# Expert routing rebuilt: keys from turned logits, shared search rounds, slots by expert, unrolled loops

**Profiler page.** How to read it: one execution, slowest core, us unless ns; L and a number is a source line. 1 busy time by engine, 2 the same in 40 slices (tenths; PEclk the granted TensorE clock), 3 DMA queues, 4 the chain that set the end, 5 groups by cost and what they waited for, 6 DMA issues and landing times. The chain is left out here.

```text
span 1103.8 us, 26900 instructions
## 1 busy us (share of the span) xinstructions
PE 859.1 (78%) x9657; PEld 681.3 (62%) x9657; DVE 703.9 (64%) x2042; ACT 477.9 (43%) x1194; POOL 442.0 (40%) x626
## 2 busy tenths in 40 slices
PE   5899999999999999999999999711113987777700
PEld 4777777777777777777777777510113665565500
DVE  4577777777777777777777776336775553333236
ACT  0455655555655556556565565300000433223117
POOL 3433333333433433333334331000003588888757
PEclk8999999999999999999999998755555999888955
DMA  6000020020020020020000000046000143333365
GB/s 231 1 8 11 12 63 12 12 63 12 9 66 12 9 66 12 8 67 12 9 12 10 11 12 9 11 128 214 0 0 18 30 79 62 62 59 60 37 198 220
DMA packets 55663, 53.18 MB, mean 48 GB/s; under 512 B 18815, under 2 KB 50496, under 8 KB 55288
## 3 DMA queue, kind: packets, MB, share of 16 engines
q1 hardware_dynamic: 44280, 43.17, 12.9%
q0 software_dynamic: 11264, 8.40, 5.7%
HBM read 35.58 MB, written 21.50 MB: 52 GB/s over the span
## 5 line engine op out<-in xcount | busy, mean ns | idle before, releaser
L484 ACT ACTIVATE pT<-ring 85x680 f32<-85x680 f32 x256 | 187.4, 732 | 262.9 <-PE ring L351 262.2
L607 DVE TENSOR_REDUCE mp<-ring 85x4 f32<-85x676 f32 x256 | 218.8, 855 | 36.5 <-PE ring L346 35.4
L346 PE MATMUL ring<-ks,qs 32*85 32x170 f32 x2048 | 209.9, 321 | 12.2 <-DVE mp L607 5.1
L351 PE MATMUL ring<-qs,ks 32*85 32x170 f32 x2048 | 212.4, 324 | 1.4 <-ACT pT L484 0.8
L346 PEld LDWEIGHTS ring<-ks,qs 32*85 32x85 f32 x2048 | 134.4, 148 | 71.3 <-DVE mp L607 39.7
L279 POOL TENSOR_TENSOR gx<-xz,tokpack 128x169 f32<-128x169 f32 x320 | 161.5, 530 | 7.2 <-DMA tokpack<-in_tokpack 7.2
L351 PEld LDWEIGHTS ring<-qs,ks 32*85 32x85 f32 x2048 | 135.8, 150 | 3.1 <-ACT pT L484 1.7
L285 POOL TENSOR_TENSOR sq<-yT 128x170 f32<-128x170 f32 x64 | 30.0, 469 | 238.5 <-DVE yT L678 238.5
L941 POOL DMA_INDIRECT xg<-h_rows,idx x64 | 64.9, 1014 | 141.3 <-issue 132.7
L370 PE MATMUL bank<-gx,tokpack 128*128 128x170 f32 x640 | 118.4, 317 | 0.0
L961 POOL DMA_INDIRECT acc_rows<-yw,sidx x64 | 101.0, 1578 | 23.0 <-issue 18.3
(11 more groups left out here) (191 smaller groups left out, 1606.2 us busy)
## 6 DMA issues: line engine op xcount, KB each, us to landing
xz<-in_xz SPq DMA_DIRECT2D x64, 182.5 KB, 3.5
acc_rows<-h_rows SPq DMA_DIRECT2D x1, 5408.0 KB, 19.9
w<-in_W SPq DMA_DIRECT2D x16, 256.0 KB, 3.4
fin<-acc_rows SPq DMA_DIRECT2D x4, 896.0 KB, 9.2
out_tokens<-fin SPq DMA_DIRECT2D x4, 896.0 KB, 3.6
h_rows<-h SPq DMA_DIRECT2D x64, 42.5 KB
h_rows<-h SPq DMA_DIRECT2D x64, 42.0 KB
tokpack<-in_tokpack SPq DMA_DIRECT2D x1, 1165.0 KB, 7.7
```

What stands on the lines that cost most here:

```text
L346: plain = mm(ring[0:HT, u, t * TP:t * TP + TP], qs[rows, (r + 3) % 4, G, half(t)], ks[rows, (r + 3) % 4, G, :], start=True, stop=True)
L351: turned = mm(ring[0:HT, 2 + u, t * TP:t * TP + TP], ks[rows, (r + 2) % 4, G, half(t)], qs[rows, (r + 2) % 4, G, :], start=True, stop=True)
L484: activation(pT[:, r % 2, G, h:h + 2].rearrange("p h t c -> p h (t c)"), ring[0:HT, 2:4, 0:2 * TP], ACT.Exp).then_inc(s_e, 1)
L607: V.tensor_reduce(mp[:, :, G, at:at + 33:32].rearrange("p t h -> p h t"), ring[0:HT, 0:2, 0:2 * TP].rearrange("p h (t c) -> p h t c", t=2) ...
```

**Timings so far.**

| | us |
|---|---|
| median of 3 executions | 1104.63 (1102.54 to 1105.92) |
| the profiled execution, its own time | 1105.58 |
| its span | 1103.8 |
| busy in the span: PE, PEld, DVE, ACT, POOL | 859.1, 681.3, 703.9, 477.9, 442.0 |
| gather issues of GpSimd, 64, mean of one | 1.014 |
| last scatter's landing begins (chain of waits) | 1058.81 |
| threshold known to first gather begins (chain of waits) | 818.5 to 844.9 |

**Task.**

```python
logits = x_flat @ Wr                      # 10816 x 8
probs = softmax(logits, axis=0)           # over all tokens, for each expert
vals, idx = top_k(probs.T, 1024)          # 8 experts x 1024 tokens
selected = x_flat[idx]
h = gelu(einsum("ecd,edf->ecf", selected, W1) + b1[:, None, :])
out_e = einsum("ecf,efd->ecd", h, W2) + b2[:, None, :]
output = zeros_like(x_flat).at[idx.reshape(-1)].add((vals[..., None] * out_e).reshape(-1, 128))
result = layernorm(x_flat + output)
```

**Patch.** The tower keeps each group's logits on the chip, turns them on TensorE (85 x 128 to 128 x 85) and maps their bits to 16-bit halves whose order is that of the logits; a partition now belongs to expert p mod 8, and a row has 680 keys. The last column of half the rows is set to zero. The search works on these keys in sixteen rounds: VectorE counts two candidates with the subtraction inside the count, ScalarE the third by a sum of signs, and one selection gives the next base. The search's constants are loaded at the program's start. The softmax is made of operations placed between the rounds, on VectorE, ScalarE and GpSimd; its DRAM round trip is gone. Expert 0's choice, ranks, offsets and slots are made first, those of the others behind it, and the indices of expert 1 before the first unit. One-hots come in halves, and a gather waits for its half of the indices. All loops of this block but the weight loads' are unrolled, and the copy of the token rows is waited for only before the first scatter. The core of the diff:

```diff
+        def keys_turned():
+            turn(b4[:, 2 * (E + NEXP):2 * (E + NEXP) + HT], lgk[:], ident[0:HT, 0:HT]).then_inc(s_kt, 1)
...
+                if r == 0 and L:
+                    pe.wait_ge(s_lk, q)
+                    keys_turned()
...
+        def keys_copied(g):
+            dve.wait_ge(s_kt, g + 1)
+            V.tensor_copy(kf[:], b4[:, 2 * (E + NEXP):2 * (E + NEXP) + HT]).then_inc(s_kc, 1)
+        def keys_mapped(g):
+            dve.wait_ge(s_kc, g + 1)
+            V.tensor_scalar(km[:].bitcast(I32), kf[:].bitcast(I32), 31, -2 ** 31, ALU.arith_shift_right,
+                            ALU.bitwise_or).then_inc(s_km, 1)
+            dve.wait_ge(s_km, g + 1)
+            V.tensor_tensor(kf[:].bitcast(I32), kf[:].bitcast(I32), km[:].bitcast(I32), ALU.bitwise_xor).then_inc(s_kx, 1)
+            dve.wait_ge(s_kx, g + 1)
+            V.tensor_copy(key[:, :, g * HT:(g + 1) * HT],
+                          kf[:].bitcast(U16).rearrange("p (n k) -> p k n", k=2)).then_inc(s_ky, 1)
...
+            if last and r == 0 and L:
+                keys_mapped(q - 1)
+            if last and r == UN - 1:
+                dve.wait_ge(s_h2, L + 1)
+                w(dve, s_kt, q)
+                V.tensor_copy(lgk[:].rearrange("p (r t c) -> p r t c", t=2, c=NEXP), h2[:, :, :, E:E + NEXP]).then_inc(s_lk, 1)
...
+        keys_copied(NG - 1)
+        keys_mapped(NG - 1)
+        dve.wait_ge(s_ky, NG)
+        pads = key[:, :, HT - 1:NKEY:HT]
+        V.tensor_scalar(pads, pads, col[:, 11:12], None, ALU.mult)
...
-        body(-1, 1)
-        for p in range(2):
-            body(0, p)
-        with eng.Fori(1, NEXP // 2 - 1) as q:
-            for p in range(2):
-                body(q, p)
-        for p in range(2):
-            body(NEXP // 2 - 1, p)
-        body(NEXP // 2, 0)
+        for e in range(-1, NEXP + 1):
+            body(e // 2, e % 2)
...
-        sp.wait_ge(s_ex, 1)
-        sp.dma_start(e_dram.rearrange("e (p t) -> p e t", p=R), pr[:]).then_inc(s_est, 16)
-        sp.wait_ge(s_est, 16)
-        sp.dma_start(pe_[:], e_dram.rearrange("e (c m) -> (e c) m", c=16)).then_inc(s_eld, 16)
...
+        pool.wait_ge(s_l, 16)
+        G.tensor_copy(lr[:], lrow[:].rearrange("p (t e) -> p e t", e=NEXP)).then_inc(s_lr, 1)
+        pool.wait_ge(s_mb, 1)
+        G.tensor_tensor(pr[:], lr[:], over(mb), ALU.subtract).then_inc(s_sh, 1)
+        pool.wait_ge(s_cs, 16 * len(first_consts))
+        G.tensor_copy(tab3[:, :, 2 * R], rowbase[:, 0:1].to_broadcast([R, NEXP]))
+        pool.wait_ge(s_tc, 1)
+        G.tensor_tensor(tab3[:, :, R:2 * R], pr[:], over(rtot), ALU.mult).then_inc(s_prob, 1)
...
+                    if (e, u) == (0, 1):
+                        pool.wait_ge(s_copy, 16)
...
+        def totals(m):
+            pe.wait_ge(s_ca, m + 1 + (m >= HALF_ROUNDS))
+            mm(bI[0][:, 3:4], blk, half_keys, start=True, stop=False)
+            mm(bI[0][:, 3:4], blkh, cnts[:], start=False, stop=True)
+            pe.wait_ge(s_cnt, m + 1)
+            mm(bI[0][:, 0:3], blk, cnt[:], start=True, stop=True).then_inc(s_sum, 1)
+        def offsets(a, b):
+            n = b - a
+            pe.wait_ge(s_nn, 1 + (a > 0))
+            mm(bX[0:R, 32:32 + 2 * n].rearrange("p (k e) -> p k e", k=2), tri[:], nn[:, :, a:b], start=True, stop=True)
+            mm(bX[0:R, 64:64 + n], ones[0:R, :], nn[:, 0, a:b], start=True, stop=True).then_inc(s_off, 1)
...
+                if (e, u) == (-1, 1):
+                    pe.wait_ge(s_cols, 1)
+                    offsets(1, NEXP)
+                    for k in range(4):
+                        tables(1, k)
+                    pe.wait_ge(s_cols, 2)
...
+        def signs_counted(row, keys, n):
+            activation(nb[:], steps[:, row, 0:1], ACT.Identity, bias=steps[:, row, 6:7], scale=-1.0).then_inc(s_nb, 1)
+            act.wait_ge(s_nb, n + 1)
+            activation(sg[:], keys, ACT.Sign, bias=nb[:], accum_out=cnts[:]).then_inc(s_ca, 1)
+        for m in range(ROUNDS):
+            w(act, s_base, m)
+            if m < HALF_ROUNDS:
+                signs_counted(m, key[:, 1, :], m)
+            else:
+                if m == HALF_ROUNDS:
+                    signs_counted(HI_ROW, key[:, 1, :], m)
+                    act.wait_ge(s_mid, 1)
+                    act.wait_ge(s_low, 1)
+                signs_counted(m + 1, low[:], m + 1)
...
+        for m in range(ROUNDS):
+            low_half = m >= HALF_ROUNDS
+            row = m + low_half
+            w(dve, s_base, m)
+            if m == HALF_ROUNDS:
+                V.scalar_tensor_tensor(low[:], key[:, 1, :], steps[:, HI_ROW, 0:1], key[:, 0, :], ALU.is_equal,
+                                       ALU.mult).then_inc(s_low, 1)
+                dve.wait_ge(s_low, 1)
+            keys = low[:] if low_half else key[:, 1, :]
+            for j in range(2):
+                ins = V.scalar_tensor_tensor(ge[:, j, :], keys, steps[:, row, 4 + j:5 + j],
+                                             steps[:, row, 0:1].to_broadcast([128, NKEY]), ALU.subtract, ALU.is_ge,
+                                             accum_out=cnt[:, 1 + j:2 + j])
             ins.then_inc(s_cnt, 1)
-        def search(i, r, keys):
-            dve.wait_ge(s_cand, r)
-            count(keys, 3)
-            dve.wait_ge(s_sum, i + 1)
-            V.scalar_tensor_tensor(junk[:], bI[0][:, 0:3], need[:, 0:1], steps[:, bass.ds(r * 6, 3)], ALU.is_ge,
-                                   ALU.mult, accum_out=inc[:]).then_inc(s_inc, 1)
-            dve.wait_ge(s_inc, r + 1)
-            V.scalar_tensor_tensor(cand[:], steps[:, bass.ds(r * 6 + 9, 3)], inc[:, 0:1],
-                                   base[:, 0:1].to_broadcast([128, 3]), ALU.add, ALU.add).then_inc(s_cand, 1)
-            dve.wait_ge(s_cand, r + 1)
-            V.tensor_tensor(base[:], base[:], inc[:], ALU.add).then_inc(s_base, 1)
-        search(0, 0, key[:, 1, :])
-        with dve.Fori(1, HI_ROUNDS) as i:
-            search(i, i, key[:, 1, :])
-        dve.wait_ge(s_base, HI_ROUNDS)
-        V.tensor_scalar(halves[:, 1, :], owner[:], base[:, 0:1], None, ALU.mult)
-        V.scalar_tensor_tensor(low[:], key[:, 1, :], base[:, 0:1], key[:, 0, :], ALU.is_equal, ALU.mult)
-        link(V.tensor_scalar(cand[:, 0:1], base[:], 1.0, None, ALU.add))
-        count(key[:, 1, :], 1)
-        dve.wait_ge(s_sum, HI_ROUNDS + 1)
-        V.tensor_scalar(need[:], bI[0][:, 0:1], -1.0, CAP - 0.5, ALU.mult, ALU.add)
-        V.memset(base[:], 0.0)
-        link(V.tensor_copy(cand[:], steps[:, HI_ROUNDS * 6 + 3:HI_ROUNDS * 6 + 6]))
-        with dve.Fori(HI_ROUNDS, ROUNDS) as i:
-            search(i + 1, i, low[:])
+            if m == 4:
+                dve.wait_ge(s_lr, 1)
+                V.tensor_reduce(mx[:], lr[:], AX.X, ALU.max).then_inc(s_mx, 1)
...
+            dve.wait_ge(s_sum, m + 1)
+            if m == HALF_ROUNDS:
+                dve.wait_ge(s_mid, 1)
+                V.tensor_scalar(need[:, 1:2], bI[0][:, 4:5], -1.0, CAP - 0.5, ALU.mult, ALU.add).then_inc(s_need, 1)
+                dve.wait_ge(s_need, 1)
+            V.scalar_tensor_tensor(junk[:], bI[0][:, 0:4], need[:, low_half:low_half + 1], steps[:, row, 0:4], ALU.is_ge,
+                                   ALU.mult, accum_out=steps[:, row + 1, 0:1]).then_inc(s_base, 1)
...
+        def counted(a, b):
+            limit = tb[:, a:b].unsqueeze(2).to_broadcast([R, b - a, R])
+            V.tensor_tensor(gt[:, a:b], lr[:, a:b], limit, ALU.is_gt)
+            link(V.tensor_tensor(eq[:, a:b], lr[:, a:b], limit, ALU.is_equal))
+            V.tensor_reduce(nn[:, 0, a:b], gt[:, a:b], AX.X, ALU.add)
+            V.tensor_reduce(nn[:, 1, a:b], eq[:, a:b], AX.X, ALU.add).then_inc(s_nn, 1)
+            for x in range(a, b):
+                V.tensor_tensor_scan(rank[:, x], eq[:, x], eq[:, x], 0.0, ALU.add, ALU.max)
+        def offset(a, b):
+            n = b - a
+            dve.wait_ge(s_off, 1 + (a > 0))
+            link(V.tensor_scalar(over_[:, a:b], bX[0:R, 64:64 + n], -1.0, float(CAP), ALU.mult, ALU.add))
+            V.tensor_tensor(room[:, a:b], over_[:, a:b], bX[0:R, 32 + n:32 + 2 * n], ALU.subtract)
+            link(V.tensor_tensor(start[:, a:b], over_[:, a:b], bX[0:R, 32 + n:32 + 2 * n], ALU.min))
+            V.tensor_tensor(start[:, a:b], start[:, a:b], bX[0:R, 32:32 + n], ALU.add).then_inc(s_cols, 1)
+            dve.wait_ge(s_cols, 1 + (a > 0))
+        def slotted(x):
+            link(V.scalar_tensor_tensor(eq[:, x], rank[:, x], room[:, x:x + 1], eq[:, x], ALU.is_le, ALU.mult))
+            V.tensor_tensor_scan(run[:, x], gt[:, x], eq[:, x], start[:, x:x + 1], ALU.add, ALU.add)
+            link(V.tensor_tensor(gt[:, x], gt[:, x], eq[:, x], ALU.add))
+            V.tensor_tensor(tab[:, x * TAB:x * TAB + R], run[:, x], gt[:, x], ALU.mult).then_inc(s_tab, 1)
...
+            for u in range(2):
+                part = slice(u * UNIT, u * UNIT + UNIT)
```

(15 more changed lines are left out.)

**Predicted.** Bound by an uncovered chain of small dependent steps between tower and first gather, with the experts behind paced by GpSimd; 19 + 17 + 11 + 3 - 5 = 45 us saved, giving 1060 us, range 1045 to 1076.

**After the run.** The kernel now needs 4.0% less time.

The changed kernel took 1060.82 us (median of 4, 1059.64 to 1063.15) against 1105.28 us for the kernel before: 44.5 us less, a ratio of 0.960 (95% interval 0.957 to 0.963). The profiled execution took 1063.15 us, its span is 1061.4 us, 42.4 us under the span of before. GpSimd, VectorE, ScalarE and TensorE were busy 446.6, 698.1, 501.4 and 875.3 us, against 442.0, 703.9, 477.9 and 859.1 before: no engine got much less work, and two got more. The time came out of waiting between small steps.

What follows compares the result with a forecast made beforehand.

Steps and rivals of the forecast that it cites:

- Opening to the first count of the search: Second block's opening (729.8) to search start (749.5): keys turned inside the tower start it near 730.3, 19 us saved.
- Search: Search of 69.0 us: sixteen rounds of about 3.0 us, 48, plus 4, make 52, so 17 us saved.
- The round: One search round, about 4.5 us before: forecast about 3.0 us with ScalarE taking the third count.
- a round was said to end on TensorE's queue: In each search round, ScalarE's two extra matmuls queue ahead of the last one on TensorE at 1.2 GHz.
- from the start of the counts to their sum: Within a search round: counts to sum should take 2.4 to 2.7 us.
- the selection: Within a search round: one selection of 0.45 us replaces three updates.
- the softmax pieces and the low half: In the search: 4 us on top of the sixteen rounds' 48.
- Threshold to first gather: Search result to first gather: 26.4 us becomes about 15.5, 11 us saved.
- the counting of the other seven experts: Between threshold and first gather: 6 us on VectorE that still precedes expert 0's indices.
- expert 0 alone ahead of the others: Between threshold and first gather: the reason given for about 15.5 us instead of 26.4, 11 us saved.
- Start of the expert loop: GpSimd's start-up bubble: expert 1's early indices and a copy no longer gating GpSimd save 3 us more.
- Tower: Eight transposes and five VectorE operations a group, TensorE nearly full: 4 us lost, and 1 for the constants.

**Why the prediction held, and where it missed.**

The forecast was 1060 us; measured were 1060.82. The main cause of the outcome is that the change shortened the chain of small dependent steps between the tower and the first gather, which nothing else covers: from the opening of the second block (the issue of its first load) to the first gather it went from 115.1 to 69.9 us, 45.2 us less, of a total 44.5 us less. Three stretches share it.

- **Opening to the first count of the search, 19 forecast, 19.5 measured.** Keys made in the tower take the logits' load, the softmax and a DRAM round trip off the path. A kernel with only a wait for such a round trip put back took 14.2 us more than the changed one (1075.01 against 1060.82), and its first count came 16.9 us later. Nothing covers this path, as forecast.
- **Search, from its first count until its result (the threshold) is known, 17 forecast, 15.0 measured.** The round was put at 3.0 us and took 3.08; a round was said to end on TensorE's queue, with two extra matmuls for ScalarE's count ahead of the last one, and it did. Inside the round two sizes missed and nearly cancelled: from the start of the counts to their sum it was put at 2.4 to 2.7 us and took 2.81, and the selection at 0.45 and took 0.27. With the matmul on constants issued ahead of ScalarE's sum a round took 2.73 us and the kernel 1057.68. With the third count back on VectorE a round took 3.58 us and the kernel 1070.17. The forecast of 52 us missed 2.0: sixteen rounds of 3.08 us are 49.3 instead of 48, and what comes on top is 4.7 instead of the 4 allowed for the softmax pieces and the low half. Not foreseen in it were the first round, 4.0 us long, since ScalarE loaded a table for 1.28 us ahead of its first count, and the second, 3.5 us, since a count ran beside GpSimd's copy of the logits (1.73 against 0.93 us). By the Trainium skill (SBUF — State Buffer, Who interferes with whom) a VectorE instruction with two SBUF inputs contends with a GpSimd instruction that reads SBUF, under an exclusive lock; the new count has two such inputs, and the trace agrees: that count ended 0.73 us after GpSimd's copy did.
- **Threshold to first gather, 11 forecast, 10.7 measured.** The size was right, and so was the remark that the counting of the other seven experts still precedes expert 0's indices (5.3 us on VectorE, forecast 6). The reason given, expert 0 alone ahead of the others, holds only in part. With all eight counted first the kernel took 1061.94 us, and the stretch only 0.6 us more. But the slots were still worked out expert by expert there: passes over 104 x 104 in place of 104 x 832, and one-hots in halves. From the threshold to the first finished one-hot that kernel took 10.1 us, the kernel before 17.8, and most of the gain lies there. What the two parts of it are worth each was not measured.
- **Start of the expert loop, 3 forecast, 0.5 measured from first gather to last scatter. This step failed.** It was said that expert 1's early indices, and a copy of the token rows that no longer holds GpSimd, shorten the idle time at the start. The 0.5 is not told from nothing: two traces with the old second block have 213.9 and 213.1 us there. The copy held nothing even before: it had landed at 765.8 us, and the first gather came at 844.9. GpSimd's wait for those indices (7.8 us) went, and its wait for the first result rows to scatter grew from 1.4 to 9.4 us. VectorE makes the early indices ahead of the first unit's input, so TensorE waited 2.2 us for that input, and its first three pairs of matmuls took 1.5 us each, at a granted clock of 0.50 from 816 to 819 us, where later pairs took 1.0. With the indices made where they were before, first gather to last scatter took 210.8 us instead of 213.4 (212.5 to 213.8 in five traces with early indices), and the kernel 1059.94 us, not told apart from 1060.82 by timing. Once it has started, GpSimd issues gathers and scatters nearly back to back: of the 213.4 us, 9.4 are this one wait and some 3.4 all its later waits, the gaps of about 0.3 us between issues aside. So only its start counts.
- **Tower, 5 lost by forecast (4 for the keys, 1 for loading constants early); 3.2 in the trace, 2.1 by timing. This term was sized too large.** The tower's part alone on the kernel before made it 2.1 us slower (ratio 1.0017, interval 1.0003 to 1.0031). The keys cost 4.3 to 4.4 us over seven groups, against 4 forecast, but between the 58th image and the last the tower catches up by 2.4 to 4.1 us on the trace of before. That step was not in the sum. It goes with a higher clock: the granted clock of 680 to 700 us was 1.00 in all seven traces with the new tower and 0.83 in the one without, and the mean clock of whole executions was 0.887 to 0.892 in ten with the new tower alone and 0.881 to 0.887 in thirteen without. Why the new tower keeps the clock high there stays open. The 3.2 us of the trace hold 2.6 us by which its first image was late, before any key was made. Three of the seven traces with the new tower start so late, and in them the second block opened 2.7 to 4.2 us later than before; in the other four it opened 0.1 to 0.4 us later. What makes the start late is not known: the four were all taken on one chip and two of the three on another. Of the constants, TensorE's first matmul shows 0.4 us (5.26 against 4.87), and by 18.6 us this is gone.

The missed terms nearly cancel: too much gain was forecast by 2.0 us on the search, 2.5 on the start of the loop and 0.3 ahead of the first gather, 4.8 in all; against that stand about 2.9 too much loss in the tower (5 against the 2.1 timed) and 0.5 too little gain at the opening, 3.4 in all. That the sum came within 1 us is in part luck.

**What to carry to other kernels.**

A stretch that is one chain of small steps, which no other work covers, gives back nearly all that is taken off it (14.2 us of the kernel's time for 16.9 us put back here); cut it at its events in the trace and price each piece. Where work is shared with a second engine, what counts is where the two results come together: a matmul that needs no new data belongs ahead of the wait, since the queue serves in order (0.35 us a round here). Work brought forward on a shared engine is only free if nothing that starts the next stage stands behind it. Before a wait is moved, look up when it really ends: the copy waited for here had landed 79 us earlier.

**What the runs showed of the hardware that was not expected.**

- Added work in the tower went along with a higher clock behind it: the changed kernel's images lagged 4.4 us more at the 58th than at the first and 0.6 us more at the last, and the granted clock from 680 to 700 us was 1.00 (2.4 GHz) where the kernel before had 0.50 (1.2 GHz) from 684 to 690 us, 0.83 in the mean.
- The same tower starts in two ways. In three of seven traces its first image ended 2.2 to 2.6 us later than in the kernel before, in the other four within 0.3 us of it: the granted clock from 40 to 45 us was 0.66 in each of the three and 1.00 in each of the four.
- VectorE's count of 680 keys took 1.73 and 2.34 us beside a GpSimd copy of 104 x 832 (1.67 and 2.27 us), and 0.93 without. Each ended 0.73 us after the copy. A count already under way when GpSimd's next pass over 104 x 832 began kept its 0.92 us (start 754.09, GpSimd's 754.66), and the copy that took 2.27 us had begun 0.2 us behind a count.
